# First two k steps of every base block first, routing and the low-rank second factor in unsplit fp32

### What is the reference?

```python
base   = einsum('btd,od->bto', x, W)                    # 1024 x 1024
logits = einsum('btd,ed->bte', x, Wr) + 5 * one_hot(language_id)      # 8 experts
topw, topi = top_k(logits, 2);  gates = scatter(softmax(topw), topi)
h      = einsum('btd,erd->bter', x, A)                  # 8 experts x rank 16
y      = base + 2 * einsum('bter,bte,eor->bto', h, gates, B)
hid    = silu(y @ W_gate.T) * (y @ W_up.T)              # 1024 -> 3584
out    = x + hid @ W_down.T                             # x: fp32 [8, 256, 1024]
```

### What does the change do?

Every W block is now loaded in two pieces: k 0 and 1 first (blocks 0 to 3 alone, 4 and 5 together, 6 and 7 together), then k 2 to 7 in rows of 3 KB. TensorE does k 0 and 1 of all blocks, the four single pieces unsplit, then the whole routing product in unsplit fp32 on x_raw, then k 2 to 7 block by block. x comes in two transfers (k 0 and 1; k 2 to 7 in 6 KB rows), A in one. The second factor is one unsplit fp32 matmul a block instead of three. The splitting of A, Wr, B and of the turned tile, and the copy of half the routing result, are gone. `HOLD` puts 10 matmuls on the zero tile between the head pieces, `TURNOVER` four before the first gate chunk; `WARM` is 12 instead of 13.

```diff
-A_CUTS = (0, 4, 8)
+A_CUTS = (0, 2, 8)
 SEEN_Y = 6
-QUARTERED = 2
+SINGLE = 4
 GU_SLOTS = 8
 TAIL = 6
-WARM = 13
+WARM = 12
 DIRECT = 4
+HOLD = (3, 3, 1, 1, 0, 2)
+TURNOVER = 4
...
-    half, quarter = KC // 2, KC // 4
-    PIECES = [(o, 0, quarter) for o in range(QUARTERED)] + [(o, quarter, half) for o in range(QUARTERED)]
-    PIECES += [(o, 0, half) for o in range(QUARTERED, OC)] + [(o, half, KC) for o in range(OC)]
+    head = KC // 4
+    PIECES = [(o, o + 1, 0, head) for o in range(SINGLE)] + [(o, o + 2, 0, head) for o in range(SINGLE, OC, 2)]
+    PIECES += [(o, o + 1, head, KC) for o in range(OC)]
...
-        hgT = sb("hgT", 101, [ER, 2, T], F32R)
+        hgT = sb("hgT", 101, [ER, T], F32)
...
-        ar = sb("ar", 160, [P, KC, 2, RC], F32R)
+        ar = sb("ar", 160, [P, KC, RC], F32)
...
-                ks = slice(A_CUTS[i], A_CUTS[i + 1])
-                sp.dma_start(a_raw[:, ks], AT[:, ks]).then_inc(d_a[i], 16)
+                ks = (slice(0, head), slice(head, KC))[i]
+                sp.dma_start(x_raw[:, ks], xT[:, ks]).then_inc(d_x[i], 16)
 
             def load_w(i):
-                o, k0, k1 = PIECES[i]
-                sp.dma_start(w_raw[:, o, k0:k1], W[o, :, k0:k1]).then_inc(d_w[i], 16)
+                o0, o1, k0, k1 = PIECES[i]
+                sp.dma_start(w_raw[:, o0:o1, k0:k1],
+                             W[o0:o1, :, k0:k1].rearrange("o p k c -> p o k c")).then_inc(d_w[i], 16)
 
             load_x(0)
-            load_w(0)
-            load_w(1)
+            for i in range(5):
+                load_w(i)
+            sp.dma_start(wr_raw[:], WrT).then_inc(d_wr, 16)
+            sp.dma_start(a_raw[:], AT).then_inc(d_a, 16)
+            load_w(5)
             load_x(1)
-            for i in range(2, 6):
-                load_w(i)
-            load_a(0)
-            sp.dma_start(wr_raw[:], WrT).then_inc(d_wr, 16)
-            load_w(6)
-            load_x(2)
-            load_x(3)
-            load_a(1)
             sp.dma_start(ids_sb[:], ids.broadcast_to([P, 1])).then_inc(d_ids, 16)
-            for i in range(7, EARLY + 4):
+            for i in range(EARLY, EARLY + 5):
                 load_w(i)
             sp.dma_start(bt_raw[:], BT).then_inc(d_bt, 16)
-            for i in range(EARLY + 4, len(PIECES)):
+            for i in range(EARLY + 5, len(PIECES)):
                 load_w(i)
...
                 for _ in range(count):
-                    MM(banks[:, BANKS - 1, :], idle[:, 0:P], idle[:], start=True, stop=True)
+                    MM(banks[:, 1, :], idle[:, 0:P], idle[:], start=True, stop=True)
...
             def route(part):
 
-                pe.wait_ge(s_arlo, part + 2)
-                pe.wait_ge(s_xlo, X_PAIRS // 2 * (part + 1))
+                pe.wait_ge(s_wr, 1)
+                pe.wait_ge(s_ar, part + 1)
+                pe.wait_ge(d_x[part], 16)
                 for k in range(A_CUTS[part], A_CUTS[part + 1]):
                     for t in range(TT):
                         at = slice(t * P, (t + 1) * P)
-                        MM(banks[:, t, 0:2 * RC], xs[:, k, 0, at], flat(ar[:, k]), start=(k == 0), stop=False,
-                           skip_group_check=True)
-                        mm = MM(banks[:, t, 0:RC], xs[:, k, 1, at], ar[:, k, 0], start=False, stop=(k == KC - 1),
-                                skip_group_check=True)
+                        mm = MM(banks[:, t, 0:RC], x_raw[:, k, at], ar[:, k], start=(k == 0), stop=(k == KC - 1))
                 if part:
                     mm.then_inc(s_route, 1)
 
-            def base(i, ks=None):
-
-                o, k0, k1 = PIECES[i]
+            def base(i):
+
+                o0, o1, k0, k1 = PIECES[i]
+                if i < DIRECT:
+                    pe.wait_ge(d_w[i], 16)
+                    pe.wait_ge(d_x[0], 16)
+                else:
+                    pe.wait_ge(s_wlo, i - DIRECT + 1)
+                for o in range(o0, o1):
+                    mm = (exact if i < DIRECT else split)(o, k0, k1)
+                return mm
+
+            def exact(o, k0, k1):
+                first = k0 == 0 and (o >= 4 or o % 2 == 0)
+                for k in range(k0, k1):
+                    mm = MM(y_at(o), w_raw[:, o, k, :], x_raw[:, k], start=(first and k == 0), stop=False,
+                            skip_group_check=True)
+                return mm
+
+            def split(o, k0, k1):
                 out = y_at(o)
                 first = k0 == 0 and (o >= 4 or o % 2 == 0)
-                if i < DIRECT:
-
-                    pe.wait_ge(d_w[i], 16)
-                    pe.wait_ge(d_x[k0 // 2], 16)
-                    for k in range(k0, k1):
-                        MM(out, w_raw[:, o, k, :], x_raw[:, k], start=(first and k == 0), stop=False,
-                           skip_group_check=True)
-                    return None
-                pe.wait_ge(s_wlo, i - DIRECT + 1)
-                if k1 <= half:
-                    pe.wait_ge(s_xlo, (k1 + 1) // 2)
-                for k in (ks or range(k0, k1)):
+                for k in range(k0, k1):
+                    if o == 0 or k0 == 0:
+                        pe.wait_ge(s_xlo, k // 2 + 1)
                     MM(out, w_hi[:, o, k, :], xs[:, k, 0], start=(first and k == 0), stop=False,
                        skip_group_check=True)
                     MM(out, w_hi[:, o, k, :], xs[:, k, 1], start=False, stop=False, skip_group_check=True)
@@ -300,13 +293,10 @@
...
             def lora(o):
                 if o == 0:
-                    pe.wait_ge(s_htl, 1)
-                    pe.wait_ge(s_btlo, 1)
-                out = y_at(o)
-                at = slice(o * P, (o + 1) * P)
-                MM(out, bt_hi[:, at], hgT[:, 0], start=False, stop=False, skip_group_check=True)
-                MM(out, bt_hi[:, at], hgT[:, 1], start=False, stop=False, skip_group_check=True)
-                MM(out, bt_lo[:, at], hgT[:, 0], start=False, stop=True, skip_group_check=True).then_inc(s_y, 1)
+                    pe.wait_ge(s_ht, 1)
+                    pe.wait_ge(d_bt, 16)
+                MM(y_at(o), bt_raw[:, o * P:(o + 1) * P], hgT[:], start=False, stop=True,
+                   skip_group_check=True).then_inc(s_y, 1)
...
-            base(EARLY + 1)
-            base(EARLY + 2, range(half, half + quarter))
+            for o in range(4):
+                base(EARLY + o)
             turn()
-            base(EARLY + 2, range(half + quarter, KC))
-            base(EARLY + 3)
-            for o in range(4):
+            base(EARLY + 4)
+            for o in range(5):
                 lora(o)
-            for o in range(4, OC):
+            for o in range(5, OC):
                 if o == SEEN_Y:
 
                     pe.wait_ge(s_halfmax, 1)
                 base(EARLY + o)
                 lora(o)
+            warm(TURNOVER)
...
 
-                dve.wait_ge(s_rl, 1)
-                step(V.tensor_tensor(logit[:], banks[:, 0:TT, ER:RC], rl[:, :, ER:RC], ALU.add))
-                step(V.tensor_tensor(logit[:], logit[:], bias[:].unsqueeze(1).broadcast_to([P, TT, E]), ALU.add))
...
             x_low(0)
+            language_bias()
+            for i in range(DIRECT, EARLY):
+                w_low(i)
             x_low(1)
-            for i in range(DIRECT, 6):
-                w_low(i)
-            ar_low(0)
-            wr_low()
-            w_low(6)
             x_low(2)
             x_low(3)
-            ar_low(1)
+            w_low(EARLY)
+            largest_logits()
+            for i in range(EARLY + 1, EARLY + 4):
+                w_low(i)
+            gates()
+            w_low(EARLY + 4)
+            half_max()
+            w_low(EARLY + 5)
             x_max()
-            language_bias()
-            w_low(7)
-            w_low(8)
-            largest_logits()
-            w_low(9)
-            w_low(10)
-            w_low(11)
-            gates()
-            w_low(12)
-            w_low(13)
-            turned_low()
-            b_low()
-            w_low(14)
-            half_max()
-            w_low(15)
+            w_low(EARLY + 6)
             b_max()
-            w_low(16)
+            w_max(6)
+            w_low(EARLY + 7)
             y_max(0)
-            w_low(17)
-            w_max(6)
+            y_max(1)
             w_max(7)
-            y_max(1)
             w_maxima()
             y_max(2)
...
+            def a_copy(part):
+                act.wait_ge(d_a, 16)
+                ks = slice(A_CUTS[part], A_CUTS[part + 1])
+                S.copy(ar[:, ks, 0:ER], a_raw[:, ks]).then_inc(s_ar, 1)
 
             def gates():
                 act.wait_ge(s_diff, 1)
                 S.activation(ex[:], ex[:], ACT.Exp).then_inc(s_exp, 1)
...
             S.copy(start_up[:], idle[:, 0:1])
             x_high(0)
+            for i in range(DIRECT, EARLY - 1):
+                w_high(i)
+            act.wait_ge(d_wr, 16)
+            S.copy(ar[:, :, ER:RC], wr_raw[:]).then_inc(s_wr, 1)
+            a_copy(0)
+            w_high(EARLY - 1)
```

(182 more changed lines are left out.)

### What does the profiler show before the change?

How to read it: one execution, slowest core, us unless ns; L and a number is a source line. 1 busy time by engine, 2 the same in 40 slices (tenths; PEclk the granted TensorE clock), 3 DMA queues, 4 the chain that set the end, 5 groups by cost and what they waited for, 6 DMA issues and landing times.

```text
span 195.2 us, 3670 instructions; the slowest of 8 cores (192.5 to 195.2 us)
## 1 busy us (share of the span) xinstructions
PE 185.3 (95%) x1599; PEld 165.0 (85%) x1599; DVE 72.9 (37%) x171; ACT 41.4 (21%) x78; POOL 2.6 (1%) x19
## 2 busy tenths in 40 slices
PE   7299998998999999999999999999999999999993
PEld 2179998996888888888888888888888888888882
DVE  0149397976312313123132231584735200111101
ACT  3147182108101011010010100554422000000000
POOL 0010000000000000000000000000000000000000
PEclk9759999999999999999999999999999999999999
DMA  4999999910789989999998542000000000000000
GB/s 60 230 292 258 297 307 346 314 60 0 194 266 293 249 289 288 276 288 281 257 304 271 199 122 97 0 0 3 0 0 3 27 27 30 27 27 3 29 27 27
DMA packets 10239, 29.62 MB, mean 152 GB/s; under 512 B 1392, under 2 KB 2928, under 8 KB 10224
## 3 DMA queue, kind: packets, MB, share of 16 engines
q1 hardware_dynamic: 10224, 29.40, 50.2%
HBM read 28.34 MB, written 1.05 MB: 151 GB/s over the span
## 4 chain that ended last, share of the span: by engine, by line
PE 89%; DMA 4%; DVE 4%; issue 0%; ACT 0%; SPq 0%; DVEq 0%
PE banks L325 50%; PE banks L344 25%; DMA w_raw<-W 4%; PE banks L280 3%; PE banks L287 2%; PE banks L289 2%; PE banks L290 2%; PE banks L263 1%; DVE w_lo L416 1%; PE banks L307 1%; PE banks L265 1%; PE banks L309 0%; PE banks L308 0%; DVE y L531 0%; DVE o_sb L576 0%
## 5 line engine op out<-in xcount | busy, mean ns | idle before, releaser
L325 PE MATMUL banks<-y,gu_ring 128*128 128x256 f16 x896 | 98.1, 273 | 1.1 <-DVE y L531 1.1
L325 PEld LDWEIGHTS banks<-y,gu_ring 128*128 128x128 f16 x896 | 87.5, 98 | 11.7 <-issue 1.3
L344 PE MATMUL banks<-h,wd 128*128 128x256 f16 x448 | 49.1, 273 | 0.0
L344 PEld LDWEIGHTS banks<-h,wd 128*128 128x128 f16 x448 | 43.8, 98 | 5.1
L537 DVE SCALAR_TENSOR_TENSOR hf<-banks,y_sc,sg 128x256 f32<-128x256 f32 x28 | 13.5, 483 | 61.2 <-ACT sg L689 61.2
L689 ACT ACTIVATE sg<-banks,y_sc 128x256 f32<-128x256 f32 x28 | 13.2, 472 | 72.9 <-PE banks L325 72.9
L287 PE MATMUL banks<-xs,w_hi 128*128 128x256 f32 x56 | 16.3, 291 | 0.6 <-DVE w_lo L416 0.6
L289 PE MATMUL banks<-xs,w_hi 128*128 128x256 f32 x56 | 15.8, 283 | 0.0
L290 PE MATMUL banks<-xs,w_lo 128*128 128x256 f32 x56 | 15.8, 283 | 0.0
L570 DVE SCALAR_TENSOR_TENSOR o_sb<-banks,h_sc,x_raw 128x256 f32<-128x256 f32 x8 | 3.9, 483 | 29.3 <-PE banks L344 29.3
L287 PEld LDWEIGHTS banks<-xs,w_hi 128*128 128x128 f32 x56 | 10.7, 191 | 0.8 <-DVE w_lo L416 0.8
(11 more groups left out here) (84 smaller groups left out, 69.2 us busy)
## 6 DMA issues: line engine op xcount, KB each, us to landing
gu_ring<-Wgu SPq DMA_DIRECT2D x28, 512.0 KB, 7.2
wd<-Wd SPq DMA_DIRECT2D x8, 896.0 KB, 9.0
w_raw<-W SPq DMA_DIRECT2D x14, 256.0 KB, 10.7
x_raw<-xT SPq DMA_DIRECT2D x4, 256.0 KB, 8.1
outT<-o_sb SPq DMA_DIRECT2D x8, 128.0 KB, 1.9
w_raw<-W SPq DMA_DIRECT2D x4, 128.0 KB, 8.1
a_raw<-AT SPq DMA_DIRECT2D x2, 256.0 KB, 8.1
bt_raw<-BT SPq DMA_DIRECT2D x1, 512.0 KB, 11.9
```

The costliest lines, as they stand in the source:

```text
L325: mm = MM(bank[:, s * T:(s + 1) * T], w[:, s, k, :], y[:, k, part], start=(at == 0 and part == 1), stop=(k == KC - 1 and part == 0), skip_ ...
L344: mm = MM(bank, wd[:, o, m, :], h[:, m, part], start=(m == ms[0] and part == 1), stop=(m == ms[-1] and part == 0))
```

### What were the times without the change?

| | |
|---|---|
| time, median of 3 | 197.06 us (196.62 to 198.57) |
| the profiled execution | 196.97 us, span 195.2 us on the slowest core (core 2) |
| spans of the 8 cores | 193.0, 192.5, 195.2, 194.9, 193.2, 193.9, 194.9, 192.6 us |
| granted clock, mean of the span | 0.991, 0.997, 0.983, 0.991, 0.989, 0.991, 0.991, 1.0 |
| busy, core 2 | TensorE 185.3 us (95%), VectorE 72.9, ScalarE 41.4, GpSimd 2.6 |
| TensorE's waits in the first 60 us, core 2 | 3.7 us for the first W piece, 0.6 us for w_lo, 1.1 us for y |
| TensorE's waits on core 3 | 2.9 us for W pieces (2 times, the longest 2.1), 1.6 us for w_lo, 1.1 us for y |
| the matmuls on the zero tile, core 2 | 0.43 us apart until 4.14 us, then five in 1.04 us |
| from the profile's start to the first gate matmul, core 2 | 44.87 us |

### What did the forecast say?

TensorE's own work at a dipping clock, plus short waits, bounds the stage up to the first gate matmul. Slowest core: +2.1 +0.6 -0.8 -0.5 = +1.4 us, or about -1 us; weighed toward the middle, 197.4 us, between 195.1 and 199.3.

### Did it help?

The edit cost 1.1% of the run time.

The changed kernel takes 199.53 us (median of 4 runs, 199.06 to 200.07) beside 196.94 us for the kernel before on the same chip: a ratio of 1.0113, 95% interval 1.0061 to 1.0165, slower by 1.1%. The profiled execution took 199.44 us; spans are 194.4 to 197.2 us, the longest on core 3.

The account below looks back on a forecast made before the run.

Parts of the forecast that it names:

- the slowest core still starts at half clock: Case for the slowest core's start: the terms +2.1 +0.6 -0.8 -0.5 sum to +1.4 us.
- the fillers keep the clock up: Case for the slowest core's start: about -1 us; full clock from 9 us on every core, without W waits, gives 195 us.
- 0.8 us of waits for w_lo and gaps: TensorE before the first gate matmul: waits for w_lo and gaps around the transposes go, saving 0.8 us.
- Fillers between the head pieces: Ten filler matmuls at the head, 0.21 us each at full clock: 2.1 us more, the same where they first run at half clock.
- Fillers at the end: Four filler matmuls before the first gate chunk lie in the 1.1 us wait for y and cost nothing.
- 0.5 us of that: Before the first gate matmul: longer work of the last two blocks hides some 0.5 us of the y scale.
- unsplit routing: Routing product: an unsplit 136-column matmul needs two passes of about 0.12 us, against 0.24 us for the pair; nothing won.
- low-rank products: Second-factor matmuls of eight blocks: from 3 x 0.12 to 2 x 0.22 us each, 0.6 us more in all.
- unsplit head steps: Unsplit k steps at the start: sixteen passes, 0.22 us each at full clock; 6.28 us on the slowest core at clock 0.54.

### Why the prediction's number was near and its reason was not

**Where the loss came from.** The forecast was 197.4 us, 195.1 to 199.3: a loss of 1.4 us if the slowest core still starts at half clock, a gain of about 1 us if the fillers keep the clock up. Measured were 199.53 us, and 197.06 x 1.0113 = 199.3 us by the ratio, at the very edge of the range, and slower by over 1%, which had been given a chance of 0.23. The main cause was not in the forecast at all: the change put VectorE's reading of the language id ahead of the low parts of the first W pair, in an engine whose program runs in order. The 0.5 KB id took 9.0 us to land, at 14.8 us; TensorE waited 2.6 to 4.2 us on five cores. On the slowest, core 3, it then ran some six microseconds at a granted clock of 0.50. With that read alone moved behind the low parts of x, the kernel took 197.20 us, a ratio of 1.0003 to the kernel before instead of 1.0113. With the same early read put into the kernel before, that one took 203.32 us, a ratio of 1.0296. That the forecast's number came near is luck: a cost that it left out stood where the costs that it named were expected.

**The step that failed.** The forecast said that ScalarE and VectorE lose work, so that W stays ahead of TensorE and 0.8 us of waits for w_lo and gaps go. The engines did lose work (VectorE 72.9 to 69.9 us busy, ScalarE 41.4 to 39.3). But the wait for w_lo did not go, it grew: 3.8 us on the slowest core, where the slowest core before had 0.6. I had counted work and not order. I also looked for the loss on a core that starts late at half clock, and for nothing or a gain on early ones; the slowest core in the trace began at 6.81 us at full clock, and it was the early cores that waited. The diff shows `language_bias()` moved up from behind `w_low(6)` and `x_max()` to ahead of the first `w_low`, and the order of the transfers shows the id issued behind 2.6 MB of W, A and x. Whether an engine is less busy says nothing on what its next instruction waits for. The Trainium skill, "Trainium Architecture — The Big Picture", section "Inside one NeuronCore", says that each engine has its own instruction stream and that they meet only through semaphores; this trace agrees, as VectorE stood 8.7 us at one while ScalarE's result lay ready from 9.2 us. The Trainium skill, "DMA: Bandwidth & Descriptors", section "Rules for kernel authors", advises to issue a transfer early, compute, and wait on its semaphore late; the kernel before did so, with the id's transfer issued at 9.6 us and read at 19.5 us on core 2.

**Fillers between the head pieces.** Forecast 2.1 us for ten. With the id read late, the kernel with the ten and the one without differ by 1.9 us up to the first gate matmul, on two cores that began within 0.04 us of each other near 9 us, and by 1.6 us in time (196.59 and 195.00 us on one chip). In the changed kernel itself eight of them lay in the wait for the id, on the cores that waited, and cost nothing there: with all ten out and the wait left in, the one run took 199.92 us. The idea that they may keep the clock up on early cores held only now and then. With the id read late and no head fillers, nine cores in two traces began by 7.2 us: two of them fell to a granted clock of 0.75 and 0.69 between 13.5 and 17 us and came to the first gate matmul some 2 us later, while seven kept 1.00. With the id read late the cores that end last begin near 9 us or later, and there the fillers do not help: on a core that began at 10.28 us the clock was at 0.61 over the 2.2 us before its first W piece, and 0.50 after it.

**Fillers at the end.** Forecast to lie in the 1.1 us wait for y and cost nothing; they cost 0.86 us in the trace. In the time it doesn't show: with the id read late the ratio to the kernel before is 1.0003 with them and 0.9994 without. The wait had gone by itself: the last two blocks carry 5.2 us of matmuls behind block 5 instead of 3.6, so VectorE had the first y tile ready before the last low-rank product ended. I forecast 0.5 us of that and did not draw the second conclusion, that fillers in a wait which vanishes become a cost.

**What held.** The unsplit routing took 3.62 us for 32 passes, 0.11 us each, where the split form took 3.7, so next to nothing was won, as the estimate of 0.12 us a pass said. The low-rank products take 0.43 us a block instead of 0.36, 0.6 us for eight. And the unsplit head steps are 0.22 us a pass at full clock, twice that at half. These terms were right; they came to little beside the wait.

**Why the cure gave no gain over the kernel before.** With the id's read out of the way a core that began at 6.47 us has a span of 191.1 us, where no core in the trace of the changed kernel had less than 194.4, yet the time is the old one. The metric is the slowest core, and in the trace that is now one whose first W piece comes at 9 to 10 us, at half clock, and which pays 1.9 us for the head fillers and 0.86 us for the last ones. Two such cores took 37.1 and 36.6 us from their first W piece to the first gate matmul; the slowest core of the kernel before, which began at 9.33 us, took 35.5. With no fillers at all and the id read late the kernel took 195.00 us, a ratio of 0.9908 (0.9856 to 0.9961) to the kernel before. Why the first W piece lands at 6 us on some cores and at 9 or 10 on others wasn't tried and stays open.

### What carries over to other kernels?

When a diff reorders an engine's program, walk that program in order and write beside each instruction when its inputs can be there: a tiny transfer that is read too early can hold an engine as long as a large one. A filler is free only inside a wait, so whenever a change moves or removes the wait, price its fillers again. And on several cores read the budget for the core that starts last, since a gain on the early ones doesn't show.

### What did the runs show of the hardware that was not expected?

- A 0.5 KB transfer issued at 5.8 us behind larger ones on the same queue landed 9.0 us later, as late as the 768 KB transfer issued just ahead of it (8.9 us). Its size bought it nothing.
- After a wait of 3.8 us TensorE's granted clock stood at 0.50 from 15 to 21.5 us, with TensorE busy for 5.5 us of them. So a wait early in the kernel cost core 3 a further 2.5 us, the two split pairs and two fillers taking 5.9 us instead of the 3.4 us of core 1, which had waited 0.3 us.
- The length of the wait alone didn't decide this. In the same execution a core that had waited 3.2 us kept a granted clock of 1.00 over that stretch, and one that had waited only 2.6 us had 0.74.
